# The reciprocal root of the norms kept in one PSUM bank, and seven banks for the rings of the dense stages

**Profile.** How to read it: one execution, slowest core, us unless ns; L and a number is a source line. 1 busy time by engine, 2 the same in 40 slices (tenths; PEclk the granted TensorE clock), 3 DMA queues, 4 the chain that set the end, 5 groups by cost and what they waited for, 6 DMA issues and landing times.

```text
span 3878.5 us, 81535 instructions
## 1 busy us (share of the span) xinstructions
PE 3509.3 (90%) x29136; PEld 1859.0 (48%) x29136; DVE 3478.2 (90%) x6345; ACT 2568.9 (66%) x4746; POOL 771.2 (20%) x448
## 2 busy tenths in 40 slices
PE   6777869999999999999999999999999787777774
PEld 4555534444444444444444444444444366666664
DVE  6777759999999999999999999999999368888886
ACT  2222217888888888888888888888888733333332
POOL 5656530000000000000000000000000035555555
PEclk9888868999999999999999999999999989888997
DMA  4333341111211121112211121112111111111100
GB/s 133 103 108 98 93 98 16 27 22 23 36 25 22 22 35 26 22 23 30 31 22 23 26 35 22 23 22 39 22 23 22 40 53 44 45 44 45 44 33 22
DMA packets 91915, 159.12 MB, mean 41 GB/s; under 512 B 18568, under 2 KB 54664, under 8 KB 85120
## 3 DMA queue, kind: packets, MB, share of 16 engines
q1 hardware_dynamic: 91520, 153.86, 18.5%
HBM read 93.01 MB, written 60.82 MB: 40 GB/s over the span
## 4 chain that ended last, share of the span: by engine, by line
PE 70%; DVE 10%; issue 9%; POOL 6%; POOLq 2%; DMA 1%; DVEq 1%; ACT 1%; SPq 0%; ACTq 0%
PE psum L651 28%; PE psum L629 20%; PE psum L638 17%; POOL o L1329 2%; PE psum L557 2%; PE psum L566 2%; POOL o_lo L1299 1%; DVE r_sin L1019 1%; DVE x_mix L1001 1%; DVE nt L963 1%; DVE nt L965 1%; POOLq L1313 1%; POOLq L1311 1%; PE psum L540 1%; POOL a_raw L1289 1%
## 5 line engine op out<-in xcount | busy, mean ns | idle before, releaser
L1051 DVE TENSOR_REDUCE max_part<-psum 128x1 f32<-128x512 f32 x4096 | 2467.9, 671 | 52.0 <-PE psum L629 51.9
L848 ACT ACTIVATE probs<-psum 128x512 f32<-128x512 f32 x4096 | 2154.7, 598 | 323.4 <-PE psum L638 319.2
L629 PE MATMUL psum<-k_stk,q_stk 48*128 48x512 f32 x4096 | 1494.2, 457 | 42.3 <-DMA k_stk<-scratch_k 30.3
L638 PE MATMUL psum<-q_stk,k_stk 50*128 50x512 f32 x4096 | 1459.0, 451 | 0.0
L651 PE MATMUL psum<-probs,v_head 128*32 128x340 f32 (+3 forms) x16384 | 1207.1, 390 | 0.1
L629 PEld LDWEIGHTS psum<-k_stk,q_stk 48*128 48x128 f32 x4096 | 659.7, 187 | 574.5 <-issue 423.9
L638 PEld LDWEIGHTS psum<-q_stk,k_stk 50*128 50x128 f32 x4096 | 651.1, 185 | 433.3 <-ACT probs L848 386.3
L651 PEld LDWEIGHTS psum<-probs,v_head 128*32 128x32 f32 x16384 | 377.4, 109 | 462.8 <-issue 440.8
L1274 POOL COPY v_head<-v_all 128x512 f32 (+1 forms) x32 | 19.6, 614 | 2339.2 <-ACT o_head L776 2339.2
L776 ACT ACTIVATE parts<-r_cos 128x512 fp32r<-128x512 f32 x64 | 40.1, 626 | 283.9 <-POOL r_cos L1238 283.9
L540 PE MATMUL psum<-ident,xn 128*128 128x128 f32 x256 | 59.8, 407 | 168.0 <-DVE xn L981 167.7
(11 more groups left out here) (144 smaller groups left out, 3789.2 us busy)
## 6 DMA issues: line engine op xcount, KB each, us to landing
q_stk<-scratch_q SPq DMA_DIRECT2D x192, 128.0 KB, 5.9
k_stk<-scratch_k SPq DMA_DIRECT2D x192, 128.0 KB, 7.6
scratch_q<-parts SPq DMA_DIRECT2D x32, 512.0 KB, 3.6
scratch_k<-parts SPq DMA_DIRECT2D x32, 512.0 KB, 4.1
scratch_o<-o_head SPq DMA_DIRECT2D x256, 34.0 KB
x_in<-in_x SPq DMA_DIRECT2D x16, 512.0 KB, 3.9
scratch_x<-x_in SPq DMA_DIRECT2D x16, 512.0 KB, 2.9
a_raw<-scratch_o SPq DMA_DIRECT2D x32, 256.0 KB
```

Of the source, the lines that this page charges most:

```text
L629: mm(psum[:, NST + n % NMX, :], q_stk[buffer(u)][rows, q0:q0 + P].bitcast(F32R), k_stk[buffer(u)][rows, k0:k0 + 512].bitcast(F32R), start= ...
L638: mm(psum[:, n % NST, :], k_stk[buffer(j)][rows, kt * P:(kt + 1) * P].bitcast(F32R), q_stk[buffer(j)][rows, q0:q0 + 512].bitcast(F32R), st ...
L848: nc.scalar.activation(probs[kt % NP][:, c * 512:(c + 1) * 512], psum[:, n % NST, :], ACT.Exp, scale=HD ** -0.5).then_inc(st_free[n % NST], 1)
L1051: v.tensor_reduce(max_part[g_off % 3][:, row, chunk:chunk + 1], psum[:, NST + n % NMX, :], AX.X, ALU.max)\
```

**Old kernel.**

| what | value |
| --- | --- |
| time, median of 3 runs | 3881.92 us (3878.39 to 3884.11) |
| the profiled execution | 3880.28 us, span 3878.5 us |
| busy: TensorE matmul, VectorE, ScalarE, GpSimd | 3509.3, 3478.2, 2568.9, 771.2 us |
| 100 to 550 us (stage one): TensorE, VectorE, GpSimd busy; granted clock | 337.1, 313.1, 259.6 us; 0.85 |
| 3350 to 3800 us (stage three): the same | 355.2, 394.0, 256.2 us; 0.89 |
| VectorE in lines 955, 957, 958, 960, 963, 965, 967 (`rsqrt`) | 71.7, 24.0, 37.7, 49.4, 52.3, 52.0, 39.0 us; together 326.1 |
| GpSimd's line 1314 in the step of rows 2 | starts 3593.25 us, takes 2.39 us |

**Task.**

```python
x  = L0_attn_x
xn = layernorm(x, eps=1e-5)
x  = x + softmax_attention(xn)     # 16 heads of 16, rotary embedding, full 2048 x 2048 scores
       + r_gated_ffn(xn)           # sigmoid(xr Wr) * (relu(xk Wk)**2 Wv), xr, xk mix x[t] and x[t-1]
xn = layernorm(x, eps=1e-5)
q, k, v = xn Wq + bq, xn Wk + bk, xn Wv + bv            # 8 heads of 64
a  = softmax over the 8 heads of (q . k) / 8            # per token
s[t] = decay * s[t-1] + (1 - decay) * a[t] * v[t]       # scan along the tokens
y  = layernorm((q * s + sigmoid(q * aug)) Wo + bo, eps=1e-6) * scale + bias
x  = x + y + tanh(xn W W1 W2 + bias)
```

**Modification.** Three of the four small tiles of `rsqrt` move from SBUF into PSUM bank 7, and the order of the factors in a Newton step changes, so that each instruction has at least one operand or its result in PSUM; the count of instructions stays at 13. The rings of stages one and three go from eight banks to seven. In stage three the four steps of a turn use 104 banks, which seven does not divide, so a turn gets one empty item, `pad`. In the attention stage bank 7 is used as before.

```diff
+NRING = NBANK - 1
+STATS = NBANK - 1
...
-        nt1 = sb("nt1", [P, 4, TT])
+        nt1 = sb("nt1", [P, TT])
...
-        full, free = sems("bank_full", NBANK), sems("bank_free", NBANK)
+        full, free = sems("bank_full", NRING), sems("bank_free", NRING)
...
-        def step3(c, before, more):
-            return ([("q", c, j) for j in range(IT)] + [("k", c, j) for j in range(IT)]
+        def step3(c, before, more, pad=False):
+            return ([("pad", c, 0)] * pad + [("q", c, j) for j in range(IT)] + [("k", c, j) for j in range(IT)]
...
             def claim(self, item):
                 k = self.place[item]
-                self.eng.wait_ge(free[k % NBANK], self.past + (k // NBANK + OPEN))
-                return psum[:, k % NBANK, :]
+                self.eng.wait_ge(free[k % NRING], self.past + (k // NRING + OPEN))
+                return psum[:, k % NRING, :]
...
+                if segment == "loop" and c == 5:
+                    banks.claim(("pad", c, 0))
+                    pe.sem_inc(banks.full(("pad", c, 0)), 1)
...
+                if segment == "loop" and c == 5:
+                    banks.arrived(("pad", c, 0))
+                    act.sem_inc(banks.free(("pad", c, 0)), 1)
...
-            def rsqrt(var, nt, eps):
-
-                val, y, tmp, half = nt[:, 0], nt[:, 1], nt[:, 2], nt[:, 3]
+            def rsqrt(var, y, eps):
+
+                n = y.shape[-1]
+                val, half, tmp = (psum[:, STATS, i * n:(i + 1) * n] for i in range(3))
                 v.tensor_scalar(val, var, eps, None, ALU.add)
                 dve.drain()
-                v.tensor_scalar(y.bitcast(I32), val.bitcast(I32), 1, None, ALU.logical_shift_right)
+                v.tensor_scalar(tmp.bitcast(I32), val.bitcast(I32), 1, None, ALU.logical_shift_right)
                 v.tensor_scalar(half, val, -0.5, None, ALU.mult)
                 dve.drain()
-                v.tensor_scalar(y.bitcast(I32), y.bitcast(I32), -1.0, float(RSQRT_SEED), ALU.mult, ALU.add)
+                v.tensor_scalar(y.bitcast(I32), tmp.bitcast(I32), -1.0, float(RSQRT_SEED), ALU.mult, ALU.add)
                 dve.drain()
                 for _ in range(3):
-                    v.tensor_tensor(tmp, y, y, ALU.mult)
+                    v.tensor_tensor(tmp, half, y, ALU.mult)
                     dve.drain()
-                    v.tensor_tensor(tmp, tmp, half, ALU.mult)
+                    v.tensor_tensor(tmp, tmp, y, ALU.mult)
                     dve.drain()
                     v.scalar_tensor_tensor(y, tmp, 1.5, y, ALU.add, ALU.mult)
                     dve.drain()
```

More of the change, by code:

```diff
@@ L139, in build @@
         mv2 = sb("mv2", [P, TT, 2])
-        nt2 = sb("nt2", [P, 4, TT])
+        nt2 = sb("nt2", [P, TT])
         second.close()
@@ L224, in __init__ @@
             def __init__(self, start, head, loop, tail, turns):
-                assert len(loop) % NBANK == 0
-                self.rounds = len(loop) // NBANK
+                assert len(loop) % NRING == 0
+                self.rounds = len(loop) // NRING
                 at_loop = start + len(head)
@@ L253, in build @@
         ring3 = Ring(ring1.end, [("op", 0, 0), ("op", 0, 1), ("t", 0, 0), ("t", 0, 1)]
-                     + step3(0, False, True) + step3(1, True, True), sum((step3(c, True, True) for c in SEG3["loop"]), []),
+                     + step3(0, False, True) + step3(1, True, True), sum((step3(c, True, True, c == 5) for c in SEG3["loop"]), []),
                      sum((step3(c, True, c < 3) for c in SEG3["tail"]), []) + [("wo", 3, 0), ("wo", 3, 1)], TURNS)
@@ L265, in claim @@
                 k = self.place[item]
-                self.eng.wait_ge(free[k % NBANK], self.past + (k // NBANK + OPEN))
-                return psum[:, k % NBANK, :]
+                self.eng.wait_ge(free[k % NRING], self.past + (k // NRING + OPEN))
+                return psum[:, k % NRING, :]
             def arrived(self, item):
                 k = self.place[item]
-                self.eng.wait_ge(full[k % NBANK], self.past + (k // NBANK + 1))
-                return psum[:, k % NBANK, :]
+                self.eng.wait_ge(full[k % NRING], self.past + (k // NRING + 1))
+                return psum[:, k % NRING, :]
             def was_read(self, item):
                 k = self.place[item]
-                self.eng.wait_ge(free[k % NBANK], self.past + (k // NBANK + 1 + OPEN))
-                return psum[:, k % NBANK, :]
+                self.eng.wait_ge(free[k % NRING], self.past + (k // NRING + 1 + OPEN))
+                return psum[:, k % NRING, :]
             def full(self, item):
-                return full[self.place[item] % NBANK]
+                return full[self.place[item] % NRING]
             def free(self, item):
-                return free[self.place[item] % NBANK]
+                return free[self.place[item] % NRING]
         def run_dense(eng, segments, step):
@@ L615, in _ @@
             end_phase(pe, 1)
-            for bank in range(NBANK):
-                pe.wait_ge(free[bank], (ring1.end - bank + NBANK - 1) // NBANK + OPEN)
+            for bank in range(NRING):
+                pe.wait_ge(free[bank], (ring1.end - bank + NRING - 1) // NRING + OPEN)
             def max_scores(turn, u, tile, c):
@@ L978, in normalise @@
                 dve.drain()
-                rstd = rsqrt(mv[:, :, 1], nt, eps)
+                rstd = rsqrt(mv[:, :, 1], nt[:, :], eps)
                 for t in range(TT):
```

**Forecast.** VectorE's norms were taken to bound the dense stages, with the matrix engine idle 167.7 us. Savings of 96 us (stage one) and 80 us (stage three), less 10 us for seven banks, gave 3,716 us, range 3,670 to 3,790 us.

**After the run.** Change in run time: -3.4%.

| kernel | median us | range, runs | ratio to before |
| --- | --- | --- | --- |
| before | 3880.84 | 3878.39 to 3884.11, 4 runs | |
| changed | 3749.01 | 3743.65 to 3753.45, 4 runs | 0.9659 (95%: 0.9642 to 0.9676) |

The change saves 132 us; the forecast of 3,716 us was a saving of 165 us. The profiled execution of the changed kernel is the fastest of its four (3743.65 us, span 3741.8 us), so differences of spans come out some 5 us larger than those of medians.

What follows compares the result with a forecast made beforehand.

Steps and rivals of the forecast that it cites:

- The mechanism: In the norms' reciprocal root, VectorE instructions wholly in SBUF wait for GpSimd's current one; touching PSUM frees them, saving 220 us.
- The cost of the root: Seven lines of the reciprocal root fall from 326.1 us over 48 norms to 106, about 0.17 us an instruction.
- The ring: Seven PSUM banks instead of eight in stages one and three cost little; 10 us deducted.
- The step that failed: VectorE loses 220 us in the norms; 6 us a step in stage one and 5 in stage three shorten the run.
- The 6 us a step of stage one: Saving over 16 steps, 96 us, taken from the matrix engine's wait of about 6.4 us a step for the normalised chunk.

**Why the prediction was mostly right, and what it missed.**

**The mechanism was right.** The forecast said that VectorE's four-number instructions of the reciprocal root were held while GpSimd worked, that an operand in PSUM would free them, and that this time lay on the path. With everything changed but the three tiles left in SBUF, the kernel took 3880.7 us, as before (ratio 0.9998, 0.9989 to 1.0008); with the tiles in PSUM it took 3749.0 us. So the place of the tiles is the main cause of the measured 132 us, 3.4%. That GpSimd was the holder is shown by the kernel before with GpSimd's rotation cut to 4 of 512 columns: the untouched root in SBUF fell from 10.1 to 2.2 us per norm in stage one and stayed at 5.4 us in stage three, where GpSimd worked on. The trace of the kernel before says the same of each instruction: 174 of the 624 instructions of the root took longer than 0.3 us, and all 174 end within 0.05 us of the end of a GpSimd instruction. In the changed kernel none of the 624 takes longer than 0.17 us.

The Trainium skill, page "SBUF — State Buffer", section "Who interferes with whom", states that VectorE shares one pair of SBUF ports with GpSimd, that a VectorE instruction with two SBUF inputs (beside a GpSimd instruction that reads SBUF) or in a two-port mode (open to `tensor_scalar`) contends with GpSimd for it, and that the one that comes later is blocked for the whole of the other. The traces agree: an SBUF `tensor_scalar` on four numbers took 2.37 us right behind one of 0.17, while the statistics instruction, with one SBUF input, took 0.41 us in both kernels.

**The cost of the root was right.** Forecast were 0.17 us an instruction and 106 us for all 48 norms, where 326 us had been; measured are 0.16 to 0.17 us and 104.2 us.

**The ring was right within a little.** A cost of 10 us was deducted for seven banks; with the shorter ring but the three tiles in SBUF the kernel took 3880.7 us, so it shows none at the old pace. In the changed kernel TensorE waits 11.0 us, about 0.9 us a step, for the bank that the logits leave; in the step from 3,468 us on, it then waits another 1.83 us for ScalarE's widened weights, so there that time is not on the path.

**The step that failed: that 220 us of VectorE go, and that 6 and 5 us a step reach the end.** VectorE's busy time fell by 116 us, not 220, and a step gained 4.8 us in stage one (77.3 us in 16 steps) and 3.8 us in stage three (60.2 us in 16). The forecast looked only at the instructions that were slow before. The scaling right behind them, SBUF to SBUF, took 0.41 us before, since the held root had lasted until GpSimd was through; once the root was short, the scaling met GpSimd itself and averaged 1.24 us in stage one and 1.03 us in the residual norm. With the output norm's scaling, that took back 94 us of VectorE's time, and the sum into x another 13 us. In stage three this comes off the gain nearly one for one: VectorE's time without work there was 168 us before and 172 us after the change, so the stage got shorter by what VectorE lost in busy time.

How much of the shortfall each part made is shown by a run of the changed kernel whose scaling reads PSUM (a constant, the chunk left out): 3717.3 us. Stage three lost 26.3 us more, with 170 us of VectorE without work, so the held scaling accounts for the 20 us that were missing there. Stage one lost only 5.6 us more, to 83 us saved where 96 were forecast: its hold moved on to the next SBUF instructions (the mixing went from 764 to 1,128 ns, the sum into x from 1,095 to 1,573 ns), and GpSimd's rotation, for which ScalarE and then VectorE and TensorE wait, now ends last. In the kernel before with the rotation cut, stage one ended at 396 us, against 455 us in the changed kernel. In the chain that ended last GpSimd's share rose from 6% to 11%, while VectorE's fell from 10% to 2%. The forecast had no term for that second limit, nor for what comes behind an instruction that no longer waits.

**A term that was not in the sum, and some luck.** The 6 us a step of stage one were to come out of TensorE's wait for the normalised chunk. That wait fell from 107.8 to 54.9 us there, which is 3.3 us a step. Another 1.6 us a step came from TensorE's own work: the transposes of the chunk and the 16 matmuls behind them took 113.5 us over the stage before and 87.8 us after. In one step before, TensorE had stood for 6.45 us, the granted clock was then 0.50 (1.2 GHz) and the 16 matmuls took 5.28 us; in one step after, it had stood for 3.74 us, the clock stayed at 1.00 (2.4 GHz) and they took 3.62 us. From 100 us to the end of stage one the granted clock rose from 0.87 to 0.94. The forecast had nothing for the clock, so stage one came as near to its 6 us a step as it did partly by luck.

**What to carry to other kernels.**

When many small instructions average far above the shortest of their kind, look at what the other engine runs at that moment: here every held one ended with a GpSimd instruction, and an operand or result in a spare PSUM bank freed all 13 of a root. But price the gain by following the order on: the first instruction behind them that lies wholly in SBUF will meet the same neighbour, so count how much GpSimd work is still left at that time, and ask whether GpSimd's own chain then ends last. Giving a bank away cost nothing measurable here at the old pace (3880.7 against 3880.8 us); at the new pace one wait of 0.9 us a step for a bank appeared in stage three.

**What the runs showed of the hardware that was not expected.**

**A PSUM source is slower where nothing is held.** The scaling of 256 columns took 407 ns from SBUF in the kernel before, where it was not held, and 537 ns from PSUM, in the output norm too, which was hardly held after the change (428 ns). The Trainium skill, page "VectorE: DVE Perf Modes", section "Why PSUM operands drop a tier", says that float32 from PSUM cannot use the two-port mode; the 130 ns agree with that. For four numbers it made no difference that matters (0.16 and 0.17 us).

**Holding is a matter of turns, not of size.** In the stage-three norm of the kernel before, line 957 took 0.17 us and line 958 right behind it 2.37 us: after a held instruction others pass until GpSimd's next one starts. So the count of held instructions follows GpSimd's work beside the norm: in stage one, where the rotation's instructions follow closely on each other, 119 of 208 were held, in stage three 55 of 416.

**TensorE's clock rose with the denser work.** Windows of one stage-three step each, in the kernel before: 46.5 us with a granted clock of 0.82 (0.87 over the whole stage); in the changed kernel (0.92 over the stage):

```profile
3468.00:3510.00 42.00, 35.06 (x217) 29.23 (x215) 36.16 (x80) 15.61 (x20) 26.70 (x11) 1.00 0.16 51
```

The columns are the stretch, its length, the busy time of TensorE's matmuls, weight loads, VectorE, ScalarE and GpSimd with their counts, the granted clock, the DMA share and GB/s. In the kernel before TensorE had idled 4.18 and 1.75 us ahead of two groups of transposes, and the query's matmuls behind them came 0.43 us apart for 6 us, then 0.23 us: the lower and the upper of the two levels (1.2 and 2.4 GHz). Over the whole run the clock went from 0.945 to 0.965. How much of the 132 us this gave by itself was not separated. In stage three, which got shorter by what VectorE lost in busy time, it can hardly have given much; in stage one TensorE's shorter matmuls come to 1.6 us a step.
